# Transposes, scores and selection of the first three token chunks moved into the last two steps of a delta-rule stage

## The chip, the cores and the metric

One NeuronCore of a Trainium2 chip runs the whole program. The time is device microseconds of one execution; a kernel's time is the median of its runs. TensorE is called PE here, VectorE DVE, ScalarE ACT, GpSimd POOL, and SyncE, which issues the transfers, SP. PE's loads of a stationary operand (PEld) overlap its products. A product of two f32 operands is counted twice in the profile (x32 for 16), a f32 transpose once.

## The reference

One decoder block on x of 4 sequences by 512 tokens by 512 features, in three parts, each with a layer norm and a residual:

```
x = x + delta_rule(layernorm(x))        # 16 heads, keys of 96, values of 192, gated output, product with Wo
x = x + set_attention(layernorm(x))     # below
x = x + ffn(layernorm(x))               # 2048 wide, ternary weights, rows quantized to 8 bits

def set_attention(h):                   # 64 sets, 2 chosen for each token
    q = h @ W_q.T + b_q
    scores = q @ desc_router.T / sqrt(512)
    scores = where(token_to_sets allows the set, scores, -inf)
    vals, idx = top_k(scores, 2)
    weights = softmax of the two, at their places, 0 elsewhere
    return weights @ ctx_2048           # (tokens, 64) by (64, 512) of the sequence
```

## The kernel before

x stays in SBUF as 16 tiles of 128 tokens by 512: tile `i * CH + c` is chunk c (of `CH` = 4) of sequence i (of `B` = 4). Three stages follow each other, each a block of five instruction streams, one for an engine; the next block starts when all five have ended. Order within an engine is the order of the code, and semaphores tie the engines together (`past` and `wait_ge` wait, `then_inc` counts).

**The delta stage** (`stage_delta_rule`) runs steps n from -2 to 64. Step n does the recurrence of head n // 4, chunk n % 4, for all four sequences, and beside it the projections of step n + 2, the inverse of a triangular matrix for n + 1 and the output product with Wo of step n - 1, which `add_x` on DVE adds to x. So the last head's chunk 0 of x is final in step 61, chunk 1 in step 62, chunk 2 in step 63, chunk 3 in step 64. Step 63 has no projection and no inverse left to run, and step 64 has only the outputs: POOL's norm factor `rn`, DVE's `gated`, ACT's `high` and DVE's `low` f16 parts, PE's `turn_output` (L926), ACT's `read_onT`, PE's `output` (L944) and DVE's `add_x` (L1500). `token_stats` on DVE (L1511, L1514) takes mean and variance of a final chunk: chunks 0 and 1 in step 62, 2 in step 63, 3 in step 64. In step 63 PE starts with `y_16` (L850), which waits for the inverse's transfer from DRAM; `y_32`, `x_32` and `y_join` (L881) build the inverse further, and `gates` and the pairs of L913 end it.

**The sets stage** (`stage_sets_and_ffn`) folds the norm and W_q into `M` (512 by 64) beforehand, so a chunk's scores are x transposed, times `M`, scaled by the row's `rstd`, plus a mask `cb`. For a chunk c: `turn(c)` on PE makes 16 transposes (L1775), `copies(c)` on ACT moves them to SBUF (L1886), `scores(c)` on PE makes 16 products (L1782), `select(c)` on DVE finds the two best sets by max and index search and marks them as `first` and `second` (L1972 to L1987), `exponential(c)` on ACT and the last two lines of `select` (L1989, L1991) give the share `w0` of the best; POOL's `sum_weights(c)` builds the weights, PE's `turn_weights(c)` (L1789) transposes them and `outputs(c)` (L1800) multiplies them by the context; `finish(c)` on DVE adds to x and takes the statistics of the FFN's norm. PE has all turns and scores ahead of `outputs(0)`; DVE has `select(0)`, `select(1)`, `finish(0)`, `select(2)`, `finish(1)`, `select(3)`, `finish(2)`, `norm(0)`, `finish(3)`, with the first quantize inside the last. Then the FFN runs over 16 tiles. SP issues the loads of the context, of the biases and of the three FFN weights (6 MB) at the start of this stage, and later small rows `grow` made from the gate bias.

## Time and profile before

| what | us |
|---|---|
| median of 3 runs (2432.44 to 2437.48) | 2435.1 |
| the profiled execution's own time | 2445.16 |
| its span in the trace | 2443.3 |
| PE busy | 2331.3 (95%) |
| DVE busy | 2117.5 (87%) |
| ACT busy | 1429.3 (58%) |
| POOL busy | 1068.5 (44%) |
| sets stage begins (first PE transpose) | 2177.80 |
| FFN begins (first transpose of a quantized tile) | 2232.30 |

Shares of busy time are means over stages with different limits. A row of a timeline gives start, duration, engine, line, operation, output and inputs, count, and in brackets the idle time before it with what ended it. The granted clock (PEclk) is a share of 2.4 GHz: 1.00 is 2.4 GHz and 0.50 is 1.2 GHz.

### The profile page before, as it was taken

Reading aid. Unit: us, or ns where it says so; the run is one execution under the profiler, and the core shown is the slowest. Engines: PE = TensorE matmul, PEld = TensorE weight load, DVE = VectorE, ACT = ScalarE, POOL = GpSimd, SP = SyncE. Lnnn points to the kernel's source line nnn. Section 1 sums busy time; section 2 is a strip of 40 time slices with the busy share of each in tenths; the row PEclk is TensorE's granted clock in tenths of the full one; section 3 lists DMA queues with packets and bytes.
Section 4 is the critical chain, followed back from the end, with each engine's and each line's share of the span. In section 5 each row is a group of like instructions: output and inputs, shape, how many; then the busy total and the mean of one; then the engine's idle time right before and its main releaser. Section 6 shows DMA issues by size and latency. Waiting matters only on the chain. (4 is left out here: it accounts for less than half of the span.)

```text
span 2443.3 us, 55402 instructions
## 1 busy us (share of the span) xinstructions
PE 2331.3 (95%) x19896; PEld 1650.2 (68%) x19896; DVE 2117.5 (87%) x4579; ACT 1429.3 (58%) x3891; POOL 1068.5 (44%) x1543
## 2 busy tenths in 40 slices
PE   5899999999999999999999999999999999778999
PEld 3677767777776767676767676777777776663554
DVE  8899999999998989999989999999898989548786
ACT  5466666666565656666666666665555555332665
POOL 3534354444434354535334544444443435214564
PEclk8899999999999999999989999999999999788999
DMA  5211122222221112222212222221111111030000
GB/s 138 58 35 50 47 54 52 54 52 54 52 54 37 51 45 63 60 63 61 56 35 57 63 60 63 61 63 37 37 34 33 21 33 22 16 122 13 22 23 27
DMA packets 289390, 120.76 MB, mean 49 GB/s; under 512 B 211510, under 2 KB 267094, under 8 KB 288604
## 3 DMA queue, kind: packets, MB, share of 16 engines
q1 hardware_dynamic: 289116, 117.21, 18.5%
q8 instruction: 159, 2.61, 0.4%
q14 instruction: 115, 0.94, 0.1%
HBM read 85.42 MB, written 31.74 MB: 48 GB/s over the span
## 5 line engine op out<-in xcount | busy, mean ns | idle before, releaser
L1322 DVE SCALAR_TENSOR_TENSOR d_y<-bank,d_cw,d_y 128x508 f32<-128x508 f32 (+2 forms) x576 | 422.3, 733 | 10.9 <-ACT d_y L1091 5.4
L710 POOL TENSOR_TENSOR d_V<-d_tok,d_kinv 128x640 f32<-128x640 f32 (+1 forms) x128 | 131.8, 1050 | 347.9 <-issue 335.5
L726 POOL TENSOR_SCALAR d_ms<-d_sso 128x4 f32<-128x4 f32 x64 | 14.6, 228 | 565.9 <-ACT d_junk L1229 565.9
L1500 DVE SCALAR_TENSOR_TENSOR x<-bank,x 128x512 f32<-128x512 f32 x256 | 173.4, 677 | 46.0 <-PE bank L944 45.9
L1091 ACT ACTIVATE d_y<-bank,d_cw 128x512 f32<-128x512 f32 x192 | 131.3, 684 | 93.1 <-PE bank L783 90.7
L1214 ACT ACTIVATE d_thg<-bank 128x384 f32<-128x384 f32 x128 | 62.3, 487 | 209.8 <-PE bank L901 209.8
L1486 DVE SCALAR_TENSOR_TENSOR d_on<-d_O,d_rn,d_gate 128x192 f32<-128x192 f32 x256 | 160.8, 687 | 1.5 <-POOL d_rn L731 1.5
L748 POOL TENSOR_SCALAR d_K<-d_tok,d_Em 128x96 f32<-128x96 f32 x256 | 148.4, 596 | 0.0
L1140 ACT ACTIVATE d_tok<-bank 128x384 f32<-128x384 f32 x256 | 125.7, 491 | 34.9 <-PE bank L803 31.0
L1098 ACT ACTIVATE d_th<-d_y 128x512 f32<-128x512 f32 x192 | 121.7, 634 | 38.0 <-DVE d_y L1328 29.6
L675 POOL TENSOR_TENSOR d_Gm<-cst,gh 128x512 f16<-128x512 f32 x128 | 141.3, 1124 | 0.1
L1343 DVE SCALAR_TENSOR_TENSOR d_yv<-d_th,d_y 128x512 f32<-128x512 f32 x128 | 94.6, 739 | 52.1 <-ACT d_th L1098 44.6
L944 PE MATMUL bank<-d_wo1h,d_onT 128*128 128x512 f16 x384 | 127.7, 387 | 7.8 <-ACT d_onT L1241 7.8
L944 PE MATMUL bank<-d_wo0h,d_onT 128*128 128x512 f16 x384 | 124.7, 379 | 4.1 <-ACT d_onT L1241 4.1
L901 PE MATMUL bank<-d_wgh,hhi 128*128 128x192 f16 x1024 | 126.3, 246 | 0.0
L901 PE MATMUL bank<-d_wgl,hhi 128*128 128x192 f16 x1024 | 126.3, 246 | 0.0
L901 PE MATMUL bank<-d_wgh,hlo 128*128 128x192 f16 x1024 | 126.3, 246 | 0.0
L1229 ACT ACTIVATE d_junk<-d_O 128x192 f32<-128x192 f32 x256 | 89.6, 351 | 54.5 <-DVE d_O L1446 40.4
L1219 ACT ACTIVATE d_Dl<-bank 128x384 f32<-128x384 f32 x128 | 62.9, 492 | 93.9 <-PE bank L913 93.9
L913 PE MATMUL bank<-d_V,d_XT 128*128 128x192 f32 x512 | 108.4, 334 | 5.5 <-DVE x L1500 5.5
L756 POOL TENSOR_SCALAR d_epsq<-d_ss 128x4 f32<-128x4 f32 x64 | 23.7, 371 | 204.2 <-ACT d_sq L1192 204.2
L1752 POOL TENSOR_TENSOR f_zv<-f_zv,f_zg 128x512 f32<-128x512 f32 x64 | 84.7, 1325 | 54.5 <-ACT f_zg L1927 33.3
(313 smaller groups left out, 7145.9 us busy)
## 6 DMA issues: line engine op xcount, KB each, us to landing
lt_blocks<-d_LT SPq DMA_DIRECT2D x64, 256.0 KB, 2.8
d_fw<-turned_gate_w SPq DMA_DIRECT2D x32, 256.0 KB, 3.1
d_XT<-x_blocks SPq DMA_DIRECT2D x128, 64.0 KB, 2.4
d_X<-x_blocks SPq DMA_DIRECT2D x128, 64.0 KB, 2.4
d_fw<-turned_val_w SPq DMA_DIRECT2D x32, 256.0 KB, 3.1
d_fw<-turned_out_w SPq DMA_DIRECT2D x32, 256.0 KB, 2.9
d_st<-in_L_attn_Wg_dram SPq DMA_DIRECT2D x16, 384.0 KB, 4.1
ternary<-d_ft SPq DMA_DIRECT2D x48, 128.0 KB, 2.1
```

What stands on the lines that cost most here:

```text
L675: nc.gpsimd.tensor_tensor(Gm[:, w, :, :], over(U, 1, B), over(gh[:, w, n, :], 2, P), ALU.mult).then_inc(s["Gm_ready"], 1)
L710: last = nc.gpsimd.tensor_tensor(V[q][:, :, lo:hi], tok[q][:, :, at:at + hi - lo], over(kinv[:, :], 2, hi - lo), ALU.mult)
L748: nc.gpsimd.tensor_scalar(K2[:, i, :], tok[st.p][:, i, K_AT:K_AT + DK], Em[st.p][:, i, P - 1:P], None, ALU.mult).then_inc(s["K2_ready"], 1)
L901: last = nc.tensor.matmul(bank[(4, 7)[pair]][:, i * DV:(i + 1) * DV], x[:, k, tile * P:(tile + 1) * P], wg[w][:, k, :], start=(e == 0), st ...
L913: last = nc.tensor.matmul(bank[at][0:rows, i * DV:(i + 1) * DV], lhsT(e), rhs(e), start=True, stop=True)
L944: last = nc.tensor.matmul(bank[(4, 7, 6, 5)[i]][:, :], o, w, start=(e == 0), stop=(e == len(terms) - 1))
L1091: nc.scalar.activation(y[(st.p + j) % 2][:, :, :].rearrange("p b t -> p (b t)"), bank[(st.p + j) % 2][:, :], ACT.Copy, scale=cw[:, ds(st.k ...
L1098: nc.scalar.activation(th[:, :, :], y[(st.p + j) % 2][:, :, :], ACT.Tanh).then_inc(s["tanh_done"], 1)
L1140: nc.scalar.activation(tok[st.pm][:, i, :], bank[2][:, 0:QKV], ACT.Copy).then_inc(s["tok_read"], 1)
L1322: nc.vector.scalar_tensor_tensor(out=yy[:, :, tap:], in0=pp[:, :, 0:P - tap], scalar=cw[:, ds(st.kp, 1), t, 3 - tap], in1=yy[:, :, tap:], ...
L1486: nc.vector.scalar_tensor_tensor(out=on[:, i, :], in0=O[:, i, :], scalar=rn[:, i:i + 1], in1=gate[:, i, :], op0=ALU.mult, op1=ALU.mult).th ...
L1500: nc.vector.scalar_tensor_tensor(out=xs, in0=bank[(4, 7, 6, 5)[i]][:, :], scalar=1.0 / (SO * SW), in1=xs, op0=ALU.mult, op1=ALU.add).then_ ...
```

## The change

Chunks 0, 1 and 2 have their transposes, copies and scores made in the delta stage, and chunks 0 and 1 their selection, share and weights too. The sets stage keeps chunk 3 whole and the selection of chunk 2. The transposed x lies in the delta stage's `wa` tiles, which no projection reads any more, the selection's small tiles in `st` and `y`. On PE, `turn_x(0)` opens step 63, `set_scores(0)` stands ahead of `y_join`, `turn_x(1)` ahead of `turn_output`; step 64 begins with `set_scores(1)` and `turn_x(2)` and ends with `set_scores(2)`. On DVE, `select(0)` follows the statistics of step 63, `share(0)` and `select(1)` open step 64, `share(1)` ends it. In the sets stage DVE has `select(2)`, the gate-bias operations, `finish(0)`, `share(2)`, `select(3)`, `finish(1)`, `share(3)`, `finish(2)`. `outputs(0)` waits for the gate bias as well as the context, since both loads count on one semaphore now. Other signals are renamed or joined (`cums_done` and `eg_ready` of the delta stage, `gb_in`, `rows_out`) to free semaphores.

On PE, from the end of `x_32` to `turn_output` in step 63, before (`d_` are tiles of the delta stage, bank a PSUM bank):

```order
L874 MATMUL bank<-d_XT,d_Y 64x32 x2
L881 MATMUL bank<-d_X,d_LT 64x64 x4
L913 MATMUL bank<-d_S,d_qT 128x192 x2
L887 MATMUL bank<-d_XT,d_YJ 64x64 x4
L913 MATMUL bank<-d_S,d_qT 128x192 x2
L926 MATMUL bank<-d_idh,d_ohl 128x128 x12
```

and at the same place now (the `wa` tiles hold the transposed x):

```order
L948 MATMUL bank<-d_XT,d_Y 64x32 x2
L1042 MATMUL bank<-M,d_wa0h 128x64 x4
L1042 MATMUL bank<-M,d_wa0l 128x64 x4
L1042 MATMUL bank<-M,d_wa1h 128x64 x4
L1042 MATMUL bank<-M,d_wa1l 128x64 x4
L955 MATMUL bank<-d_X,d_LT 64x64 x4
L987 MATMUL bank<-d_S,d_qT 128x192 x2
L961 MATMUL bank<-d_XT,d_YJ 64x64 x4
L987 MATMUL bank<-d_S,d_qT 128x192 x2
L1028 MATMUL bank<-cst,x 128x128 x16
L1000 MATMUL bank<-d_idh,d_ohl 128x128 x12
```

The scores of chunk 0 stand ahead of the joining product, and the transposes of chunk 1 ahead of those of the outputs.

On DVE, from the last state operation of step 63 to the low parts of step 64, before:

```order
L1477 MEMSET d_S 96x384 x2
L1435 SCALAR_TENSOR_TENSOR d_gate<-d_thg,bank 128x384
L1486 SCALAR_TENSOR_TENSOR d_on<-d_O,d_rn,d_gate 128x192 x4
L1494 TENSOR_TENSOR d_ohl<-d_on,d_ohl 128x4x128
L1495 TENSOR_TENSOR d_ohl<-d_on,d_ohl 128x4x64
```

and now, up to the gated outputs:

```order
L1561 SCALAR_TENSOR_TENSOR d_gate<-d_thg,bank 128x384
L469 TENSOR_SCALAR d_st<-d_st 128x4
L471 RECIPROCAL w<-d_st 128x4
L448 SCALAR_TENSOR_TENSOR d_st<-bank,set_rstd,cb 128x64 x4
L452 MAX d_st<-d_st 128x8 x4
L454 TENSOR_TENSOR d_st<-d_st 128x4
L456 MAX_INDEX d_st<-d_st 128x8 x4
L458 CAST d_st<-d_st 128x8
L462 TENSOR_TENSOR d_y<-cst,d_st 128x256
L463 TENSOR_TENSOR d_y<-cst,d_st 128x256
L1612 SCALAR_TENSOR_TENSOR d_on<-d_O,d_rn,d_gate 128x192 x4
```

The share of chunk 0 and the whole selection of chunk 1 stand between the gate of step 63 and the gated outputs of step 64.

On PE at the start of the sets stage, before:

```order
L1775 MATMUL bank<-cst,x 128x128 x32
L1782 MATMUL bank<-M,s_xT 128x64 x16
L1775 MATMUL bank<-cst,x 128x128 x16
L1782 MATMUL bank<-M,s_xT 128x64 x16
L1775 MATMUL bank<-cst,x 128x128 x16
L1782 MATMUL bank<-M,s_xT 128x64 x16
L1789 MATMUL bank<-cst,s_wt 64x128 x4
L1782 MATMUL bank<-M,s_xT 128x64 x16
L1800 MATMUL bank<-s_ctxs,s_wT 128x512 x4
```

and now:

```order
L1901 MATMUL bank<-cst,x 128x128 x16
L1915 MATMUL bank<-cst,wt 64x128 x4
L1908 MATMUL bank<-M,s_xT 128x64 x16
L1926 MATMUL bank<-s_ctxs,s_wT 128x512 x4
```

Three of four groups of transposes and three of four groups of score products have left the stretch ahead of the first output products.

The diff, cut to its core:

```diff
+def select_set(nc, v, s, c, scores, rstd, cb, iota, tiles):
...
+    v.wait_ge(s["rstd_ready"], c + 1)
+    v.wait_ge(s["sc_done"], B * c + B)
+    for i in range(B):
+        nc.vector.scalar_tensor_tensor(out=score[:, i, :], in0=scores[:, i * NSET:(i + 1) * NSET], scalar=rstd[:, c, i:i + 1],
+                                       in1=cb[:, c, :], op0=ALU.mult, op1=ALU.add).then_inc(s["scored"], 1)
...
+def set_share(nc, v, s, c, eg, den, w0):
...
+    v.wait_ge(s["eg_ready"], c + 1)
+    nc.vector.tensor_scalar(den, eg, 1.0, None, ALU.add).then_inc(s["w0_ready"], 1)
...
+def set_scale(nc, pool, s, c, smv, var, rstd, half):
...
+def set_weights(nc, pool, s, c, eg, first, second, wt):
...
+        xT = [tile[:, :, :].rearrange("p k n -> p (k n)").bitcast(F32)[:, 0:D] for pair in wa for tile in pair]
...
+                if n >= NS - 1:
+                    for at in (0, 1) if n == NS - 1 else (2,):
+                        past(pool, "aggr", B * at + B)
+                        set_scale(nc, pool, ss_, at, smv, set_var, set_rstd, mhalf)
+                if n == NS:
+                    for at in range(2):
+                        t = chosen(at)
+                        set_weights(nc, pool, ss_, at, t["eg"], t["first"][0], t["second"][0], wt)
...
+            def turn_x(at):
+                past(pe, "tail_done", 3 * NS)
+                past(pe, "x_added", B * (NS - 3 + at))
+                for i in range(B):
+                    if B * at + i > 1:
+                        pe.wait_ge(ss_["xT_ready"], B * at + i - 1)
+                    for k in range(KC):
+                        last = nc.tensor.transpose(bank[i % 2][:, k * P:(k + 1) * P], x_sb[:, i * CH + at, k * P:(k + 1) * P], ident)
+                    last.then_inc(ss_["xT_done"], 1)
+
+            def set_scores(at):
+                if at == 0:
+                    past(pe, "tok_read", B * NS)
+                    past(pe, "S_ready", B * NS)
+                elif at == 1:
+                    pe.wait_ge(ss_["scored"], B)
+                else:
+                    past(pe, "x_added", B * NS)
+                for i in range(B):
+                    pe.wait_ge(ss_["xT_ready"], B * at + i + 1)
...
+                if n == NS - 1:
+                    turn_x(0)
+                if n == NS:
+                    set_scores(1)
+                    turn_x(2)
...
+                    if n == NS:
+                        set_scores(2)
                     return
...
+                if n == NS - 1:
+                    set_scores(0)
                 y_join(st)
...
                 turn(3)
+                if n == NS - 1:
+                    turn_x(1)
...
+                if n == NS - 1:
+                    copies(0)
+                if n == NS:
+                    exponential(0)
+                    copies(2)
...
+                                 (T_, lambda: tokens(st, 3)), (n == NS - 1, lambda: copies(1)), (O_, lambda: read_onT(0)), (O_, lambda: read_onT(1)), (n == NS, lambda: exponential(1)),
...
+                if n == NS:
+                    share(0)
+                    select(1)
...
+                                 (O_, lambda: add_x(2)), rec(11), (O_, lambda: add_x(3)), (n >= NS - 2, token_stats), (n == NS - 1, lambda: select(0)), (n == NS, lambda: share(1)), rec(12), (P_, lambda: conv(st, 2, 2)),
...
                 if c == 0:
-                    pe.wait_ge(s["ctx_in"], 16)
+                    pe.wait_ge(s["ctx_in"], 32)
                     pe.wait_ge(s["xT_ready"], NT)
...
-            turn(0)
-            turn(1)
-            scores(0)
-            turn(2)
-            scores(1)
             turn(3)
-            scores(2)
             turn_weights(0)
             scores(3)
             outputs(0)
...
+            select(2)
             nc.vector.reciprocal(gr[:, :], gam[:, 0:1]).then_inc(s["part_done"], 1)
...
-            select(0)
-            select(1)
             finish(0)
-            select(2)
+            share(2)
+            select(3)
             finish(1)
+            share(3)
...
-            select(3)
             finish(2)
```

## Rows read from the trace of the kernel before

**Rows 1.** Windows by stage: busy time of each engine, PEclk, DMA share, GB/s.

```profile
2177.80:2202.33 24.53, 24.53 (x199) 23.90 (x200) 8.22 (x51) 9.36 (x19) 9.61 (x16) 0.93 0.90 334
2202.33:2232.30 29.97, 22.79 (x42) 8.44 (x41) 29.52 (x96) 4.39 (x8) 7.45 (x14) 0.68 0.00 1
```

**Rows 2.** The chain that ended last, sets stage: start, duration, what.

```profile
2177.80 5.35 PE bank L1775 x32
2183.14 3.52 PE bank L1782 x32
2186.67 1.75 PE bank L1775 x16
...
2201.17 1.93 PE bank L1800 x4
...
2221.53 1.07 PE bank L1789 x4
...
2223.27 7.19 PE bank L1800 x8
2230.46 1.84 issue
```

**Rows 3.** Timeline of DVE in the sets stage: start, duration, instruction, wait before.

```profile
2202.33 1.54 DVE L1999 SCALAR_TENSOR_TENSOR x<-bank,s_w,x 128x512 f32<-128x512 f32 x2 [3.54 <-PE bank L1800]
...
2207.76 0.83 DVE L1972 SCALAR_TENSOR_TENSOR s_score<-bank,s_rstd,cb 128x64 f32<-128x64 f32 x4
...
2211.01 0.16 DVE L1989 TENSOR_SCALAR s_den<-s_eg 128x4 f32<-128x4 f32 x1
...
2211.30 1.40 DVE L1999 SCALAR_TENSOR_TENSOR x<-bank,s_w,x 128x512 f32<-128x512 f32 x2
...
2220.12 1.39 DVE L1999 SCALAR_TENSOR_TENSOR x<-bank,s_w,x 128x512 f32<-128x512 f32 x2
...
2231.79 0.41 DVE L2064 TENSOR_SCALAR f_hq<-f_hr 128x512 bf16<-128x512 f32 x1
```

**Rows 4.** Timeline of PE, steps 63 and 64 of the delta stage.

```profile
2125.83 1.06 PE L850 MATMUL bank<-d_X,d_LT 64*64 64x32 f32 x16 [4.78 <-DMA d_X<-x_blocks]
...
2137.96 1.11 PE L881 MATMUL bank<-d_X,d_LT 128*64 128x64 f32 x8 [0.96 <-ACT d_XT L1175]
...
2144.84 0.50 PE L944 MATMUL bank<-d_wo1h,d_onT 128*128 128x512 f16 x1 [1.62 <-ACT d_onT L1241]
...
2156.17 1.49 PE L913 MATMUL bank<-d_Dl,d_PT 128*128 128x192 f32 x8
2164.35 1.46 PE L926 MATMUL bank<-d_idh,d_ohl 128*128 128x128 f16 x12 [6.68 <-DVE d_ohl L1495]
```

**Rows 5.** Timeline of ACT: the copies of one chunk's transposes.

```profile
2187.15 2.07 ACT L1886 ACTIVATE s_xT<-bank 128x512 f32<-128x512 f32 x4 [3.32 <-PE bank L1775]
```

**Rows 6.** Windows of a few microseconds or less: the granted clock (PEclk).

```profile
2124.00:2126.00 2.00, 0.17 (x4) 0.17 (x5) 0.00 (x0) 0.00 (x0) 1.28 (x3) 0.63 0.29 66
2141.50:2142.00 0.50, 0.50 (x4) 0.38 (x4) 0.00 (x0) 0.26 (x1) 0.00 (x0) 0.92 0.00 0
2146.00:2148.00 2.00, 2.00 (x6) 0.74 (x5) 0.69 (x1) 0.00 (x0) 0.00 (x0) 0.50 0.00 0
2182.50:2183.00 0.50, 0.50 (x7) 0.50 (x6) 0.00 (x0) 0.28 (x2) 0.50 (x2) 0.96 1.07 370
```

**Rows 7.** Timeline of DVE in step 64.

```profile
2160.95 1.41 DVE L1486 SCALAR_TENSOR_TENSOR d_on<-d_O,d_rn,d_gate 128x192 f32<-128x192 f32 x4 [1.47 <-POOL d_rn L731]
...
2174.12 0.69 DVE L1500 SCALAR_TENSOR_TENSOR x<-bank,x 128x512 f32<-128x512 f32 x1 [0.39 <-PE bank L944]
...
2177.11 0.36 DVE L1514 BATCH_NORM_AGGREGATE smv<-d_fw 128x2 f32<-128x6 f32 x4
```

**Rows 8.** DMA issues in the sets stage: KB, us from issue to landing.

```profile
s_ctxs<-in_ctx_dram SPq DMA_DIRECT2D x1, 512.0 KB, 6.1
...
gate_rows<-s_gpart SPq DMA_DIRECT2D x1, 12.0 KB, 18.3
```

More of the change, by code:

```diff
@@ L437 @@
+def set_weights(nc, pool, s, c, eg, first, second, wt):
+    pool.wait_ge(s["eg_ready"], c + 1)
+    pool.wait_ge(s["hit_ready"], 2 * c + 2)
+    nc.gpsimd.tensor_tensor(second, second, over(eg, 2, NSET), ALU.mult).then_inc(s["wt_ready"], 1)
+    pool.wait_ge(s["wt_ready"], 2 * c + 1)
+    nc.gpsimd.tensor_tensor(wt[:, c, :, :], first, second, ALU.add).then_inc(s["wt_ready"], 1)
 class Step:
@@ L992, in step @@
                         nc.tensor.matmul(bank[3][:, 0:NS * B], U, g_all, start=True, stop=True)
-                        nc.tensor.matmul(bank[3][:, NS * B:], ones[:, :], g_all, start=True, stop=True).then_inc(s["cums_done"], 1)
+                        nc.tensor.matmul(bank[3][:, NS * B:], ones[:, :], g_all, start=True, stop=True).then_inc(s["set_done"], 1)
                         pe.wait_ge(s["set_read"], 1)
@@ L1057, in step @@
                 if n == 0:
-                    pe.wait_ge(s["set_read"], 2)
+                    pe.wait_ge(s["set_read"], 4)
                 gates(st, 0)
@@ L1286, in step, with copies, exponential @@
                 if n == 0:
-                    a.wait_ge(s["eg_ready"], 2)
+                    a.wait_ge(s["set_read"], 3)
+                def copies(at):
+                    for i in range(B):
+                        a.wait_ge(ss_["xT_done"], B * at + i + 1)
+                        if at:
+                            a.wait_ge(ss_["sc_done"], B * (at - 1) + i + 1)
+                        nc.scalar.activation(xT[i], bank[i % 2][:, :], ACT.Copy).then_inc(ss_["xT_ready"], 1)
+                def exponential(at):
+                    a.wait_ge(ss_["gap_ready"], at + 1)
+                    nc.scalar.activation(chosen(at)["eg"], chosen(at)["gap"], ACT.Exp).then_inc(ss_["eg_ready"], 1)
+                if n == NS - 1:
[3 more added lines that the diff above has]
+                    copies(2)
                 P_, T_, R_, O_ = st.project, st.turn, st.recur, st.output
@@ L1662, in stage_sets_and_ffn @@
         ffn = {name: fsem(name) for name in f_names}
-        stored = [fsem(f"stored{p}") for p in range(2)]
+        stored = keep["stored"]
         block = ctx.enter_context(nc.Block())
@@ L1898, in _ @@
             a.wait_ge(s["made"], 1)
-            copies(0)
-            copies(1)
-            copies(2)
-            exponential(0)
             copies(3)
             weights(0)
-            for c in range(1, CH):
-                exponential(c)
-                weights(c)
+            exponential(2)
+            weights(1)
+            exponential(3)
+            weights(2)
+            weights(3)
             def round_h(t):
```

165 lines of the change are left out of this document (88 added, 77 removed).

## The prediction

> **What bounds the kernel now.** I read the windows by stage first, then the chain of work that ended last, then the timelines of DVE and PE where the chain passes. Only two stretches are touched: the end of the delta stage (steps 63 and 64, from 2121.05 us) and the sets stage (from 2177.80 us). In the sets stage the bound changes hands. Up to 2202.33 PE is busy in all of 24.53 us and DVE in 8.22 of them; from there to 2232.30 DVE works 29.52 of 29.97 us [rows 1]. The chain shows what PE does in the first part: a chunk's 16 transposes take 1.75 us, its 16 score products (counted x32) 3.52 us, the first 32 transposes 5.35 us, and only at 2201.17 does the first output product start. The chain then runs through DVE and comes back to PE for the last four output products, 7.19 us, and a wait of 1.84 us [rows 2]. That wait ends when DVE has quantized the first FFN tile at 2231.79. From the first add to there DVE runs `finish(0)` in 5.43 us, a selection with its share in 3.54 (the share begins at 2211.01, so 0.29 of them, and 3.25 the selection), `finish(1)` and the next selection in 8.82 (so 5.28 is a `finish`), and 11.67 from `finish(2)` to the quantize [rows 3]. The FFN behind it is not changed, so the change is worth what this quantize moves.
>
> The end of the delta stage is one dependent chain with gaps on PE. In step 63 PE waits 4.78 us for the transferred inverse, 0.96 for ACT before the joining product at 2137.96, and 1.62 for the turned outputs at 2144.84; after its last product (2156.17 plus 1.49, so 2157.66) it is empty for 6.68 us [rows 4].
>
> **What is lost in the delta stage**, one moved piece after the other.
>
> `turn_x(0)`: 16 transposes, 1.75 us [rows 2], stand where PE waits 4.78 us [rows 4]; the pauses for ACT's copies (four in 2.07 us [rows 5]) fit there too. Cost 0; without that cover 1.75 us or more.
>
> `set_scores(0)`: 3.52 us [rows 2] ahead of the joining product, of which a wait of 0.96 us covers that much [rows 4]. At the full clock 2.6 us are left. But PE stood at half here: granted 0.63 in 2124 to 2126, and back at full only in 2141.5 to 2142 [rows 6]. At half, the scores take 7.04 and 6.1 us are left. If the clock comes back where it did, scores that start at 2137.0 do 2.25 us of their work in 4.5 us and the other 1.27 at full: 5.8, less 0.96 is 4.8 us; the four product groups behind them, which filled 2137.96 to 2142.39 mostly at half, then run at full and give back 1.8. I take 3.0.
>
> `turn_x(1)`: four groups of 0.44 us on two banks, the last two each waiting for a copy of 0.52 us [rows 2, 5]: about 2.5 us. ACT has the last copies in its queue before it may read the turned outputs, so the 1.62 us wait stays behind them. Bounds 1.75 (copies hidden) and 4.3 (transposes at half).
>
> `select(0)` on DVE: 3.25 us [rows 3] ahead of the gate of step 63. It holds that step's outputs back by some 0.9 us against PE's last product, but the next item waits longer, for PE, so 0; 0.9 if that cover goes.
>
> `set_scores(1)` and `select(1)`: this is the new wait. Before, the gated outputs of the last chunk start at 2160.95, released by POOL [rows 7], 3.29 us after PE's last product. Now DVE has `select(1)` queued ahead of them, and its scores start on PE only when that product ends: 3.52, plus about 0.2 for the handover, plus 3.25 is 6.95 us. Behind it wait the gated outputs, ACT's high part, DVE's low part, PE's transposes and the last output products, all serial. Loss 3.66 us; 7.2 if the scores run at half; not much below 3.5, since both pieces are serial. `turn_x(2)` and its copies end before ACT is wanted for the high part; POOL's new work stands behind the norm that DVE needs or in its idle stretches; the two exponentials meet an idle ACT: 0.
>
> `set_scores(2)`: may start after the last add (2174.12 plus 0.69) and takes 3.52 us, to 2178.4. DVE's statistics ended near 2177.5 [rows 7] and the stage changed at 2177.80. Loss 1.0, bound 4.5 at half.
>
> Sum: 3.0 + 2.5 + 0 + 3.66 + 1.0 = 10.2 us later at the stage change.
>
> **What is gained in the sets stage**, counted from its start (2177.80 before). PE now has 16 transposes (1.75), 4 small ones (1.07 at half, so about 0.5) and 16 score products (3.52): done at 5.8. `outputs(0)` also waits for the context and the gate bias, 6.1 us after their issue at the start [rows 8]: it starts at 6.3 instead of 23.37, and the first add, 1.16 behind it, comes at 7.45 instead of 24.53. `select(2)` and the gate-bias operations end on DVE by 7.3 and are hidden. From the add on, DVE has 5.43 + 0.29 + 3.25 + 5.28 + 0.29 + 11.67, one selection less than before, so by DVE alone the quantize comes at 33.7. PE must keep up: two output products took 1.93 us at full, so four are under 3.9; four at half took 7.19, with 1.74 from the turning of their weights to their start [rows 2]. With the first two groups at full and the last two at half, as in the trace, `outputs(2)` follows the first add of `finish(1)`, 17.2 to 24.4, and the last group runs 26.2 to 33.4. The quantize came 1.33 after that group's end (2230.46 to 2231.79), so at 34.8; before, at 53.99. Gain 19.15; 20.3 with PE at full throughout.
>
> The FFN's weights don't stop this. The DMA share is 0.90 up to 2202.33 and 0.00 behind it [rows 1], so the large transfers end by 24.5; the last small ones follow the 18.3 us of `gate_rows` [rows 8], issued near 7.3 as before, so near 28. The FFN now wants them at about 37.
>
> **Net:** 10.2 lost and 19.15 gained is 9.0 us faster. The profiled execution's own time is 2445.16 us (span 2443.3 and 1.9 around it), so 2436.2 in its terms. It stands 10.06 above the median of the runs shown, so 2426.1 against 2435.1, rounded to 2426.
>
> **A rule weighed.** From 2177.80 to 2183.14 PE did nothing but f32 transposes [rows 2], and in 2182.5 to 2183 the granted clock was back at 0.96 [rows 6]: transposes count as work for the clock here. The Trainium skill ("TensorE: Matmul & The Clock Gate", section on PE-mode transpose) says that transposes don't bring the full clock. By that rule `turn_x(0)` could not hold the clock over the gap before 2125.83 and the sum would stay at 2426; by the row it can, and the sum would be that of (a).
>
> **Rivals.** (a) The clock holds through step 63, since `turn_x(0)` fills 1.75 us of the 4.78. From 2125.83 to 2142.39 PE works 16.56 us less gaps of some 1.4, so 15.1, mostly at half. At full that is some 7.7, plus 3.52 of scores and 1.1 of waits for ACT: 12.3, so 4.2 earlier in spite of the scores. The outputs, at 0.50 in 2146 to 2148 [rows 6], gain 1.8 at full. Step 63 costs 2.5 - 4.2 - 1.8 = -3.5 instead of +5.5: 2417. Against: the transposes end some 2.5 us before the transfer lands, and the products that follow are small.
> (b) PE falls to half already in `outputs(0)`. Then groups of 7.19 with 1.74 between them start at 6.3, the last ends at 40.3, the quantize comes at 41.6 and the gain is 12.4: 2433. If it falls in `outputs(1)`, the gain is 16.2: 2429. For: from 2202.33 to 2232.30, with little but these products on PE, the clock stood at 0.68 on average [rows 1]. Against: two groups ran at full there.
> (c) Slower: PE stays at half through steps 63, 64 and the sets stage. The delta stage then loses 6.1 + 4.3 + 7.2 + 4.5 = 22.1, and `outputs(0)` starts 5.2 later than in (b), a gain of 7.2: 14.9 slower, 2450. It decides once the half clock holds in both stretches. Against: in both, the clock came back while the work went on [rows 6].
> (d) The change doesn't do what it says: `outputs` or the FFN turn out to wait for something else than PE's queue, a transfer for one, and the gain only pays the losses: 2435.
>
> **How the numbers follow.** Forecast 0.54, (a) 0.25, (b) 0.14, (c) 0.03, (d) 0.04. The forecast's own range is 2421 to 2430, from the bounds of `set_scores(0)`, of `turn_x(1)` and of the gain. Eight times in ten takes most of (a) and the near half of (b): 2416 to 2432. A measurement of this kernel can tell about 0.2%, 4.9 us, from no change, so faster means below 2430.2: nearly all of the forecast and of (a) and some of (b), 0.82. Within 0.2%: 0.14. Slower: 0.04.
>
> **What would show it.** The stage should start about 10 us later than 2177.80, with the gated outputs of step 64 released by DVE's own selection instead of POOL. In the sets stage the first add should come about 7.5 us after the start and the quantize about 35, with one selection between `finish(0)` and `finish(1)` and none behind. The forecast is wrong if the stage starts hardly later (the clock, rival a), if `outputs` take 7 us from the first group on (b), or if the FFN's first products wait for a transfer (d).

## The result, and the profile after

The changed kernel takes 2425.92 us (median of 13 runs) where the kernel before takes 2435.1; the ratio is 0.9963, 95% interval 0.9951 to 0.9975. That is 0.37% faster, and more than the 0.2% that can be told from no change.

The two profiled executions can't be subtracted as a whole: 2427.59 and 2445.16 us of own time lie 17.6 apart, but the transferred inverse of step 63 already arrives at 2115.88 instead of 2125.83, 9.95 us sooner, and PE's products with `d_K` in step 62, ahead of all the work that was moved, start at 2107.90 instead of 2119.51. In the traces of the experiments, which do the same work up to there, that point lies anywhere from 2106.37 to 2118.63. So both traces are read in stretches that begin at a common point: the first product of the inverse's step (`y_16`), PE's last product of step 63, the stage change, the first add, the quantize.

| stretch | before | after | difference | forecast |
|---|---|---|---|---|
| `y_16` to the end of PE's last product of step 63 | 31.83 | 37.71 | +5.88 | +5.5 |
| from there to the gated outputs of step 64 | 3.29 | 7.46 | +4.17 | +3.66 |
| from there to the stage change | 16.85 | 18.21 | +1.36 | +1.0 |
| stage change to the quantize | 53.99 | 33.74 | -20.25 | -19.15 |
| quantize to the end of the span | 211.51 | 212.80 | +1.29 | 0 |

Sum: 7.55 us faster in the two traces, 9.2 in the medians.

Timeline of PE in steps 63 and 64 of the changed kernel, which answers to [rows 4] (start, duration, instruction, count, idle time before with what ended it):

```profile
2115.88 0.66 PE L924 MATMUL bank<-d_X,d_LT 64*64 64x32 f32 x16 [2.50 <-DMA d_X<-x_blocks]
...
2125.19 1.97 PE L1042 MATMUL bank<-M,d_wa0h 128*128 128x64 f32 x8
...
2132.21 1.12 PE L955 MATMUL bank<-d_X,d_LT 128*64 128x64 f32 x8
...
2137.32 3.04 PE L1028 MATMUL bank<-cst,x 128*128 128x128 f32 x16
2140.20 0.83 PE L1000 MATMUL bank<-d_idh,d_ohl 128*128 128x128 f16 x12
...
2152.10 1.49 PE L987 MATMUL bank<-d_Dl,d_PT 128*128 128x192 f32 x8
...
2164.43 1.46 PE L1000 MATMUL bank<-d_idh,d_ohl 128*128 128x128 f16 x12 [5.05 <-DVE d_ohl L1621]
```

`turn_x(0)` fits in the wait: 2.50 us of it are left where 4.78 stood. `set_scores(0)` begins at 2125.19 and the joining product at 2132.21, so it takes 7.02 us. `turn_x(1)` stands right ahead of the turned outputs.

Windows of the same stretch (PE, PEld, DVE, ACT and POOL busy, granted clock, DMA share, GB/s), which answer to [rows 6]:

```profile
2116.00:2118.00 2.00, 2.00 (x39) 1.84 (x40) 0.76 (x3) 0.00 (x0) 0.32 (x1) 1.00 0.00 0
2118.00:2120.00 2.00, 2.00 (x27) 1.94 (x24) 0.41 (x1) 0.87 (x4) 0.00 (x0) 0.54 0.00 0
...
2126.00:2128.00 2.00, 2.00 (x11) 2.00 (x11) 0.93 (x2) 1.01 (x2) 0.00 (x0) 0.50 0.00 0
2137.00:2138.00 1.00, 1.00 (x6) 0.91 (x6) 0.00 (x0) 0.37 (x2) 0.00 (x0) 0.50 0.00 0
2138.50:2139.00 0.50, 0.50 (x4) 0.27 (x2) 0.00 (x0) 0.50 (x1) 0.00 (x0) 0.85 0.00 0
```

The clock is full for the first products of the inverse's step, falls to half in 2118 to 2120 though PE is busy, stays there through all of `set_scores(0)`, and comes back in `turn_x(1)`, too late for anything but the output products.

Timelines of DVE and POOL in step 64, which answer to [rows 7]:

```profile
2157.23 0.86 DVE L448 SCALAR_TENSOR_TENSOR d_st<-bank,set_rstd,cb 128x64 f32<-128x64 f32 x4 [0.60 <-PE bank L1042]
...
2159.84 0.42 DVE L462 TENSOR_TENSOR d_y<-cst,d_st 128x256 f32<-128x256 f32 x1
2160.18 0.95 DVE L463 TENSOR_TENSOR d_y<-cst,d_st 128x256 f32<-128x256 f32 x1
2161.05 1.39 DVE L1612 SCALAR_TENSOR_TENSOR d_on<-d_O,d_rn,d_gate 128x192 f32<-128x192 f32 x4
```

```profile
2156.82 1.02 POOL L797 TENSOR_TENSOR d_rn<-d_ms,d_mhalf 128x4 f32<-128x4 f32 x1
...
2159.86 0.99 POOL L488 TENSOR_TENSOR wt<-d_y 128x256 f32<-128x256 f32 x1
```

POOL's norm factor is there at 2157.84, but the gated outputs start at 2161.05 with no idle time ahead of them: `select(1)` holds them.

The chain that ended last in the sets stage (start, duration, what), which answers to [rows 2]:

```profile
2179.26 1.94 PE bank L1901 x16
...
2181.64 3.52 PE bank L1908 x32
2185.16 1.93 PE bank L1926 x4
...
2196.17 6.66 PE bank L1926 x8
...
2204.50 7.19 PE bank L1926 x8
```

Windows of that stage, split at the first add, which answer to [rows 1], and DVE's first add and first quantize, which answer to [rows 3]:

```profile
2179.26:2186.32 7.06, 7.06 (x55) 6.43 (x56) 4.27 (x27) 2.61 (x6) 4.79 (x8) 1.00 0.82 240
2186.32:2213.41 27.09, 22.12 (x42) 8.11 (x40) 26.39 (x76) 4.18 (x7) 6.08 (x12) 0.69 0.59 239
```

```profile
2186.32 1.54 DVE L2096 SCALAR_TENSOR_TENSOR x<-bank,w,x 128x512 f32<-128x512 f32 x2 [1.07 <-PE bank L1926]
...
2213.00 0.41 DVE L2162 TENSOR_SCALAR f_hq<-f_hr 128x512 bf16<-128x512 f32 x1
```

PE's lead is down from 24.53 us to 7.06. From the first add on DVE works 26.39 of 27.09 us, and the output products beside it fall to half from `outputs(2)` on, as before.

### The profile page after: what moved, and what is told of

Its sections match the earlier page's. It is cut to its first block and busy times, and to the rows that moved or that the text cites. A ratio compares the mean times of both kernels' runs of the same rounds, so it can differ in the third digit from the quotient of the medians.

```text
span 2425.8 us, 55383 instructions
## 1 busy us (share of the span) xinstructions
PE 2325.0 (96%) x19873; PEld 1646.8 (68%) x19896; DVE 2117.5 (87%) x4579; ACT 1426.9 (59%) x3891; POOL 1066.2 (44%) x1543
```

## The experiments

All ran against the kernel before, and the ratios are to it; the changed kernel's own is 0.9963. Runs of one kernel lie up to 26 us apart, so what an edit does is read in the stretch that it touches. The table gives four stretches of each profiled execution, counted from the end of PE's products with `d_K` in step 62.

| kernel | to PE's last product of step 63 | to the stage change | to the first add | to the quantize | ratio, 95% interval |
|---|---|---|---|---|---|
| before | 36.61 | 20.14 | 24.53 | 29.46 | |
| changed | 42.81 | 25.67 | 7.06 | 26.68 | 0.9963 (0.9951 to 0.9975) |
| late select | 45.38 | 21.57 | 7.05 | 27.18 | 0.9955 (0.9938 to 0.9972) |
| and late copies | 42.45 | 22.19 | 7.06 | 26.83 | 0.9961 (0.9948 to 0.9974) |
| scores in the wait | 34.68 | 24.57 | 7.05 | 27.18 | 0.9932 (0.9919 to 0.9945) |
| filler of 8 | 43.22 | 25.76 | 7.05 | 26.60 | 0.9970 (0.9949 to 0.9991) |
| filler of 14 | 39.47 | 25.73 | 7.05 | 26.65 | 0.9927 (0.9906 to 0.9948) |
| scores in the wait, split turn | 31.27 | 25.07 | 7.05 | 27.37 | 0.9910 (0.9890 to 0.9929) |
| chunk 2 back | 45.31 | 23.79 | 14.30 | 26.91 | 0.9988 (0.9971 to 1.0005) |
| outputs first | 44.88 | 24.81 | 6.12 | 39.39 | 1.0001 (0.9987 to 1.0016) |
| outputs first, filled | 44.98 | 24.86 | 6.11 | 26.80 | 0.9964 (0.9950 to 0.9978) |
| all moves | 31.14 | 21.85 | 6.31 | 39.60 | 0.9937 (0.9916 to 0.9957) |
| all but outputs | 30.99 | 22.03 | 7.05 | 27.41 | 0.9900 (0.9878 to 0.9921) |
| filled everywhere | 30.53 | 19.53 | 6.11 | 26.80 | 0.9879 (0.9860 to 0.9899) |

A stretch varies from trace to trace as well. Five of these kernels have the changed kernel's code up to the end of step 63 (late select, late copies, chunk 2 back, and both with outputs first), and with the changed kernel they spread from 42.45 to 45.38 us in the first stretch: in two of the six the first product group of the inverse's step took 0.66 us, at full clock, and in four 1.06 or 1.07, at half.

### Is it select(1) that holds step 64?

On DVE, `select(1)` goes behind the low parts:

```diff
                 if n == NS:
                     share(0)
-                    select(1)
...
-                                 ... (O_, low), (P_, lambda: conv(st, 1, 1)), ...
+                                 ... (O_, low), (n == NS, lambda: select(1)), (P_, lambda: conv(st, 1, 1)), ...
```

> Theory (a new wait): in the changed kernel the gated outputs of step 64 wait for DVE's select(1), 7.62 us after PE's last product of step 63 instead of 3.29. With select(1) put behind DVE's low parts, the gated outputs start on POOL's norm factor again, about 3.3 us after that product, and select(1) fits in the 4 us in which DVE waits for the first output product. ACT has the four copies of chunk 2 ahead of the high part, which then sets the pace at about 2160.0 in the changed kernel's times (2.5 us earlier than its 2162.47). The sets stage starts about 2.5 us sooner: 2423.5. Rival (the selection is not what holds step 64, its late start is PE's scores and the clock): no change, 2426; or select(1), moved, holds the first add back instead and at least 1 us of the 2.5 is lost again.

DVE in step 64 of that kernel:

```profile
2161.51 1.41 DVE L1612 SCALAR_TENSOR_TENSOR d_on<-d_O,d_rn,d_gate 128x192 f32<-128x192 f32 x4 [1.25 <-POOL d_rn L797]
...
2168.30 0.42 DVE L463 TENSOR_TENSOR d_y<-cst,d_st 128x256 f32<-128x256 f32 x1
2170.08 0.69 DVE L1626 SCALAR_TENSOR_TENSOR x<-bank,x 128x512 f32<-128x512 f32 x1 [1.36 <-PE bank L1018]
```

The releaser is POOL again, and the selection ends 1.36 us before the first add needs DVE. From PE's last product to the stage change it takes 21.57 us instead of 25.67; 1.5 of these 4.1 us are the turned outputs and output products, which had more of the full clock in this run, so the move itself is worth 2.6, where 2.5 was expected. (The turned outputs took 0.84 us instead of 1.46 behind a wait of 2.48 us instead of 5.05, so part of the 1.5 may be the move's too; that is not settled.) The gated outputs start 4.28 us behind PE's last product and not the 3.3 expected: `select(0)`, which stands ahead of DVE's gate and `d_O` in step 63, delays ACT's squares and so POOL's norm factor by 1.0 us. With `select(1)` in front that was hidden. In the time of the whole kernel they don't show: 0.9955 and 0.9963 have overlapping intervals, and step 63 took 2.6 us longer in the profiled run.

The second kernel of this kind also puts two of chunk 2's four copies behind the high part:

```diff
                 if n == NS:
                     exponential(0)
-                    copies(2)
+                    copies(2, (0, 1))
...
-                                 ... (O_, high), ...
+                                 ... (O_, high), (n == NS, lambda: copies(2, (2, 3))), ...
```

> As the run before, and on ACT only two of chunk 2's four copies stay ahead of the high part. Theory: the high part starts as the gated outputs end, so from PE's last product of step 63 to the first turned output of step 64 it takes about 0.6 us less than with the four copies in front, 3.1 us less than in the changed kernel: 2422.8. Rival (ACT's copies don't stand in the way): the same as the run before.

The high part starts 1.44 us behind the gated outputs instead of 2.04, the 0.6 that was expected. Then 0.24 is lost again, on DVE and POOL:

```profile
2160.88 0.93 DVE L1620 TENSOR_TENSOR d_ohl<-d_on,d_ohl 128x512 f16<-128x512 f32 x1 [0.91 <-ACT d_ohl L1344]
```

```profile
2160.54 0.72 POOL L488 TENSOR_TENSOR wt<-d_y 128x256 f32<-128x256 f32 x1
```

The low part takes 0.69 us elsewhere and 0.93 here, where POOL's last operation of `set_weights(0)` runs beside it. Again the stretch is 3.5 us shorter and the whole kernel's time (0.9961) can't tell it.

### Where do the losses of step 63 come from?

`set_scores(0)` goes from ahead of the joining product to right behind `turn_x(0)`, into the wait for the transferred inverse:

```diff
                 if n == NS - 1:
                     turn_x(0)
+                    set_scores(0)
...
-                if n == NS - 1:
-                    set_scores(0)
                 y_join(st)
```

> set_scores(0) stands right behind turn_x(0), in the wait for the transferred inverse, instead of ahead of the joining product. Theory (set_scores(0) costs 4 us because it runs at half clock in a dense part of the chain, 7.02 us): in the wait it runs at the full clock in 3.5 us, of which the 2.5 us that PE waits there cover most; from the first product of the inverse's step to the joining product it takes about 9 to 12.1 us instead of 16.33, and that first product starts about 1 us later: 3 to 6 us sooner in all, 2420 to 2423. Rival (the clock of step 63 is at half whatever stands there, and the wait was no cover since the transfer lands as PE gets there): the scores cost 3.5 us or more ahead of the inverse and save 7.0 behind it, at most 3 us sooner; or, if the transfer's landing moves with PE's earlier work, no gain at all: 2426.

PE in that kernel, from the scores to the joining product and up to the turned outputs:

```profile
2121.80 1.00 PE L1042 MATMUL bank<-M,d_wa0h 128*128 128x64 f32 x8
...
2125.41 0.66 PE L924 MATMUL bank<-d_X,d_LT 64*64 64x32 f32 x16
...
2132.85 0.68 PE L955 MATMUL bank<-d_X,d_LT 128*64 128x64 f32 x8 [0.96 <-ACT d_XT L1284]
2133.46 1.64 PE L987 MATMUL bank<-d_S,d_qT 96*128 96x192 f32 x4
...
2137.52 3.33 PE L1028 MATMUL bank<-cst,x 128*128 128x128 f32 x16
```

The scores take 3.6 us at full clock, the inverse's step begins 0.9 us later against the last product of step 62, and from there to the joining product it takes 7.44 us: less than the 9 to 12 expected, and less than the 12.13 before, where no scores stood there at all. So it is the clock that makes this stretch long. In time: 0.9932, the interval wholly below the changed kernel's.

To see whether the work in the wait or the scores' new place counts, filler was put into the wait and nothing moved: products whose result nobody reads.

```diff
                 if n == NS - 1:
                     turn_x(0)
+                    for e in range(8):
+                        nc.tensor.matmul(lev[:, :], idh[:, :], hhi[:, 0, 0:512], start=True, stop=True)
```

> As changed, with eight products of 128x512 f16 more, whose result nobody reads, behind turn_x(0) in the wait for the transferred inverse: 1.75 us of dense work at the full clock, and nothing moved. Theory (the losses of step 63 are the half clock, which comes as PE stands idle in that wait): the stretch from the first product of the inverse's step to the joining product, with set_scores(0) in it, falls from 16.33 us to about 11 (7.44 as with the scores in the wait, and 3.52 for the scores at full): 2420.5. Rival (the scores' place counts, not the clock; the filler is only more work): 16.3 us as before or more, 2426.

It came out as the rival has it: 16.18 us, 0.9970. But PE still stood idle for 0.94 us ahead of the inverse's step. The next kernel has `range(14)`:

> As the run with the filler, but 14 products instead of eight: they last 3.0 us, past the transfer's landing, so that PE has no idle time (0.94 us with eight) between the transposes and the inverse's step. Theory (it is idle time of PE just ahead of the small products that brings the half clock): the stretch from the first product of the inverse's step to the joining product falls from 16.2 us to about 11, the first product starts 0.3 to 0.6 us later: 4.5 us faster than the changed kernel. Rival (the clock falls in the small products themselves; the scores helped by being moved out from there and by chance): 16 us again.

```profile
2119.32 3.19 PE L1052 MATMUL bank<-hhi,d_idh 128*128 128x512 f16 x14
2123.39 0.66 PE L924 MATMUL bank<-d_X,d_LT 64*64 64x32 f32 x16 [0.89 <-DMA d_X<-x_blocks]
...
2129.80 1.10 PE L1042 MATMUL bank<-M,d_wa0h 128*128 128x64 f32 x8
...
2131.66 1.92 PE L1042 MATMUL bank<-M,d_wa1h 128*128 128x64 f32 x8
```

Now 11.82 us, about the 11 expected, with the scores where the change has them: the first half of them at full, the second at half. In time 0.9927, 0.36% or 8.8 us below the changed kernel by more work alone. That is more than the 4.5 us expected and than the 3.3 that the profiled run's first stretch shows; at 2430.73 it was the slowest of the six, four of which lay at 2415 to 2417, so no trace shows where the rest is gained. With the scores where they were, it is the clock that makes the stretch shorter, so the scores' place matters because of it. What brings the clock down in this step is not shown. The idle time that the theory names was not taken away (0.89 us), and the clock fell in this run too, only later: some 8 us behind the first product, where it fell after 2.5 us with eight products. PE came out of step 62 at full clock in this run (1.54 us for the products with `d_K`, 2.60 with eight) and reached the wait sooner. That alone doesn't hold the clock: late copies and both kernels with outputs first had the same 1.54 and no filler, and took 16.49 to 18.12 us. Why 0.9 us of idle time let the clock fall so much sooner after eight products than after 14 stays open.

With the scores in the wait, `turn_x(1)` was cut in two: groups 0 and 1 where PE waits for ACT ahead of the joining product, with their copies in an idle stretch of ACT, groups 2 and 3 where all four stood:

```diff
+                if n == NS - 1:
+                    turn_x(1, (0, 1))
                 y_join(st)
...
-                    turn_x(1)
+                    turn_x(1, (2, 3))
...
-                                 (R_, copy_yj), (R_, lambda: read_qs(0)), ... (n == NS - 1, lambda: copies(1)), ...
+                                 (R_, copy_yj), (n == NS - 1, lambda: copies(1, (0, 1))), (R_, lambda: read_qs(0)), ... (n == NS - 1, lambda: copies(1, (2, 3))), ...
```

> set_scores(0) in the wait as in the run that moved it, and turn_x(1) in two halves: two groups ahead of the joining product, where PE waits 0.96 us for ACT, their copies on ACT where it waits 1.26 us between the joining copy and the first read of the queries; two groups where all four stood. Theory (turn_x(1) costs 2.9 us at half clock because its last copies stand ahead of the turned outputs): the joining product starts at most 0.2 us later, and from there to the turned outputs it takes 6.0 to 6.5 us instead of 7.84: 1.4 to 1.8 us sooner than with the scores alone. Rival (ACT's other reads hold the turned outputs, not the copies): less than 0.5 us.

```profile
2124.12 1.09 PE L1028 MATMUL bank<-cst,x 128*128 128x128 f32 x8
2125.15 0.68 PE L955 MATMUL bank<-d_X,d_LT 128*64 128x64 f32 x8
2125.76 0.92 PE L987 MATMUL bank<-d_S,d_qT 96*128 96x192 f32 x4
...
2128.84 0.83 PE L1000 MATMUL bank<-d_idh,d_ohl 128*128 128x128 f16 x12
```

The joining product stands 7.44 us behind the first product of the inverse's step again, and from it to the turned outputs it takes 3.69 us instead of 7.84, more than twice the gain expected: the transposes now fill the idle time ahead of the joining product, and the clock, which fell right there in the run before (0.92 against 1.64 for the same four products), holds to the end of the step. 0.9910.

### What is the bound in the sets stage?

Chunk 2 goes back: its transposes, copies and scores leave step 64, and the sets stage makes them ahead of those of chunk 3.

```diff
                 if n == NS:
                     set_scores(1)
-                    turn_x(2)
...
-                    if n == NS:
-                        set_scores(2)
...
+            turn(2)
             turn(3)
+            scores(2)
             turn_weights(0)
             scores(3)
```

> Transposes, copies and scores of chunk 2 go back from step 64 to the sets stage, ahead of those of chunk 3; everything else as changed. Theory (what PE does ahead of the first output product sets the sets stage, and DVE the rest): the first add comes 5.3 us later after the stage's start (1.75 for the transposes, 3.52 for the scores), about 12.3 instead of 7.06; the stage starts about 1.4 us sooner, as the scores of chunk 2 stood alone at the end of step 64 while its transposes were covered; the stretch from first add to quantize stays at about 26.7. Net 3.9 us slower than the changed kernel: 2430. Rival (the sets stage is held by the context's transfer or by DVE's selections and not by PE's prefix): the first add comes less than 2 us later, and the kernel stays at 2425 to 2426.

```profile
2183.11 5.35 PE L1899 MATMUL bank<-cst,x 128*128 128x128 f32 x32 [3.98 <-PEq L535]
...
2195.87 3.70 PE L1924 MATMUL bank<-s_ctxs,s_wT 64*128 64x512 f32 x8
```

The first add comes 14.30 us after the stage's start, 7.24 later and not 5.3: two chunks' transposes take 5.35 us, as in [rows 2], since the second chunk's wait for ACT's copies, so one more costs 3.4 and not 1.75. From there to the quantize nothing changes (26.91), and step 64 gets 1.88 shorter. That is 5.6 us slower instead of 3.9, and the medians give 0.9988. The kind is as expected, the size is not: one chunk in front of the first output product is worth 7 us.

Next, `outputs(0)` ahead of `scores(3)`, which it doesn't need:

```diff
             turn_weights(0)
-            scores(3)
             outputs(0)
+            scores(3)
```

> In the sets stage outputs(0) stands ahead of the 16 score products of chunk 3, everything else as changed. Theory (PE's prefix sets the first add, and DVE alone everything behind it): outputs(0) no longer waits for the 3.6 us of scores(3) but for the context and the gate bias, 4.4 us after the stage's start: the first add comes 1.2 to 1.8 us sooner, at 5.3 to 5.9 instead of 7.06, and the quantize, 26.7 behind the first add, as much sooner: about 32.2 after the stage's start instead of 33.74, 2424.4. Rival (PE's half clock in outputs(2) and outputs(3) sets the quantize, not DVE): the stretch from first add to quantize grows by what the first add gains, and nothing is won: 2426.

```profile
2179.94 1.94 PE L1901 MATMUL bank<-cst,x 128*128 128x128 f32 x16 [0.33 <-PEq L535]
...
2184.83 5.85 PE L1926 MATMUL bank<-s_ctxs,s_wT 64*128 64x512 f32 x8 [2.52 <-DMA s_gb<-in_L_ffn_gate_b_dram]
2190.61 7.09 PE L1908 MATMUL bank<-M,s_xT 128*128 128x64 f32 x32
...
2216.95 7.19 PE L1926 MATMUL bank<-s_ctxs,s_wT 64*128 64x512 f32 x8 [0.68 <-ACT s_wT L2014]
```

A window of that run (PE, PEld, DVE, ACT and POOL busy, granted clock, DMA share, GB/s):

```profile
2190.00:2195.00 5.00, 5.00 (x22) 4.39 (x21) 2.82 (x10) 0.00 (x0) 1.27 (x2) 0.50 1.03 439
```

The first add does come 0.94 us sooner, but the quantize 11.8 later, 45.51 after the stage's start: PE waits 2.52 us for the gate bias, the clock falls inside `outputs(0)` (5.85 us; such a group takes 3.70 at full and 7.19 at half), and the scores and all three other groups of outputs run at half. Then PE is the bound, and DVE waits for it. The theory fell; this is the rival (b) of the prediction, started by an edit. To tell the idle time from the outputs themselves, three products that nobody reads fill it:

```diff
             turn_weights(0)
+            for i in range(3):
+                nc.tensor.matmul(bank[7][:, :], ident, x_sb[:, i * CH + 3, :], start=True, stop=True)
             outputs(0)
             scores(3)
```

> As the run with outputs(0) ahead of scores(3), and three products of 128x512 f32, whose result nobody reads, in the 2.52 us in which PE waits there for the gate bias and the context. Theory (that idle time costs the clock, and the rest follows): outputs(0) at the full clock in 3.7 us, scores(3) in 3.6, the second half of the outputs at half as in the changed kernel; the quantize 32.5 to 34 us after the stage's start instead of 45.51. Rival (output products with 64 rows can't hold the clock, and only the scores ahead of them carried it): outputs(0) falls to half in its first half, and the quantize stays at 43 to 46.

```profile
2182.97 2.74 PE L1931 MATMUL bank<-x,cst 128*128 128x512 f32 x6
2185.64 3.70 PE L1926 MATMUL bank<-s_ctxs,s_wT 64*128 64x512 f32 x8
...
2204.04 3.70 PE L1926 MATMUL bank<-s_ctxs,s_wT 64*128 64x512 f32 x8 [0.68 <-ACT s_wT L2016]
2214.18 0.58 PE L1946 MATMUL bank<-f_idb,f_hq 128*128 128x128 bf16 x4 [6.44 <-DVE f_hq L2164]
```

With the idle time filled every group of outputs runs at full, more than was expected, and the quantize is at 32.91. The idle time was the cause. The same run settles the bound: with all outputs at full the stretch from first add to quantize is 26.80 us, with the last two groups slowed it is 26.68 in the changed kernel, where DVE waits only 0.35 us for the last group. So DVE sets it in both. Where the second group slows too (4.68 us in the kernel with all but outputs) it is 27.41, and with all four slowed 39.39.

### Do the moves add up?

One kernel with all of them (late select and copies, scores in the wait, split turn, outputs first without filler), and one without the last:

> All the moves in one kernel: select(1) behind the low parts, two of chunk 2's copies behind the high part, set_scores(0) in the wait, turn_x(1) in two halves, outputs(0) ahead of scores(3). Theory (the pieces lie on different stretches of one chain and add up): about 7.5 for the scores, 3.5 for the selection and the copies, 1.5 for the halves and 1.5 for the outputs less what the clock's phase gives or takes: 12 to 14 us below the changed kernel, 2412 to 2414. Rival (PE falls to half clock elsewhere as the chain gets shorter, and takes back half): 2418 to 2420.

> The run with all the moves, less one: scores(3) stands ahead of outputs(0) again, as in the changed kernel. Theory (the moves of the delta stage add up, and only outputs(0) ahead of scores(3) spoiled the sum, since PE then stands idle ahead of outputs(0) and all output products run at half clock): the delta stage as with all the moves (52.99 us from the end of step 62's last product to the stage's start), the sets stage as in the changed kernel (33.7 to 34.4 from its start to the quantize): 86.7 to 87.4 from that product to the quantize against 102.22, so 15 us below the changed kernel, 2411. Rival (the sets stage falls to half clock because it is reached sooner, not because of the order in it): the quantize comes 45 us after the stage's start again, and the kernel is at 2422.

All moves gave 0.9937. The delta stage has become 15.5 us shorter (52.99 from step 62's last product to the stage change, against 68.48), and the sets stage gives most of that back, with 39.60 us behind the first add. With `scores(3)` back in front that is 27.41, 87.48 us in all against 102.22, and the kernel takes 2410.36 us, ratio 0.9900.

The last kernel has all moves, the filler ahead of `outputs(0)`, and filler in step 64: nine products behind `turn_x(2)` and five between the turned outputs and the output products.

```diff
                 if n == NS:
                     set_scores(1)
                     turn_x(2)
+                    for e in range(9):
+                        nc.tensor.matmul(lev[:, :], idh[:, :], hhi[:, 0, 0:512], start=True, stop=True)
...
                         turn_output(st, 1)
+                        for e in range(5 if n == NS else 0):
+                            nc.tensor.matmul(lev[:, :], idh[:, :], hhi[:, 0, 0:512], start=True, stop=True)
                         for i in range(B):
                             output(st, i)
```

> The run with all moves of the delta stage, outputs(0) ahead of scores(3) with the three products that fill its wait, and filler in step 64 too: nine products of 128x512 f16 behind turn_x(2), where PE waits 2.14 us, and five between the turned outputs and the output products, where it waits 1.2; nobody reads their results. Theory (idle time of PE brings the half clock, and it can be filled at no cost): the output products of step 64 all run at full (4.3 us instead of 6.7 with half of them at half), the sets stage starts 1.5 to 2.4 us sooner after them, and the quantize comes 33 us after its start instead of 34.46: 84 from the end of step 62's last product to the quantize instead of 87.48, 2407. Rival (the filler stands in the way of the turned outputs, or the clock is lost all the same): no gain, 2410, or up to 2 us slower.

```profile
2153.68 2.11 PE L1056 MATMUL bank<-hhi,d_idh 128*128 128x512 f16 x9
2155.97 0.84 PE L1000 MATMUL bank<-d_idh,d_ohl 128*128 128x128 f16 x12 [0.18 <-DVE d_ohl L1626]
...
2158.19 0.39 PE L1018 MATMUL bank<-d_wo1h,d_onT 128*128 128x512 f16 x1 [0.30 <-ACT d_onT L1356]
```

The output products of step 64 start at full (0.39 us for one, where the changed kernel has 0.61) and stay there; from the first of them to the stage change it takes 9.39 us, where the run without filler has 11.54. In all 82.97 us to the quantize. The ratio, 0.9879, is the lowest; its interval overlaps with that of 0.9900, so that the filler's last 4.5 us are shown in the stretches and not in the median.

## Why the prediction was right in its time and where its steps missed

The forecast was 2426.0 us with a range of 2416 to 2432; measured 2425.92. The two ends of the mechanism are shown: what is lost is lost in steps 63 and 64 (11.41 us, forecast 10.2), and what is gained is the wait for PE's lead (20.25, forecast 19.15). In the traces' own times the stage starts only 1.46 us later (2179.26 against 2177.80), which the prediction had named as a sign against it; the 11.41 show once both are counted from `y_16`. By its steps:

- **`turn_x(0)`, 0.** As forecast: 2.50 us of the wait are left. In this trace the first 2 us of the inverse's step also had the full clock; in four of the five other traces with the same code up to there they had not, so that can't be counted on.
- **`set_scores(0)`, 3.0.** About right by two errors and some luck. It was taken as 4.8 at a clock that comes back on the way, less 1.8 given back by the products behind it. The clock did not come back: the stretch to the joining product grew by 4.20, and the four product groups behind it took 5.11 instead of 4.43. What was given back came from the output products: 1.68 us from the first of them to the last product. That sums to 3.2. The luck is the trace: in the four where the inverse's step began at half, the whole stretch from `y_16` to PE's last product took 40.08 to 40.27 us instead of 37.71, a loss of some 8.3 for this term and the next where 5.5 was forecast. The kernel before has one trace, so how far its 31.83 varies is not known.
- **`turn_x(1)`, 2.5.** 2.88, begun at half clock, of which 0.20 came back in the shorter wait for the turned outputs.
- **`select(0)`, 0.** Hidden, but only by `select(1)`: with that moved away 1.0 us showed, the 0.9 named for the case that the cover goes.
- **`set_scores(1)` and `select(1)`, 3.66.** The mechanism is shown by the late select; the size was 4.17. The term that was mis-sized is the selection, 3.82 us instead of 3.25: its last operation took 0.95 instead of 0.42 while POOL's `set_weights(0)` ran. The forecast had put POOL's new work in its idle stretches and costed it at nothing, without asking what DVE does there.
- **`set_scores(2)`, 1.0.** 1.36 in its stretch, of which 0.2 came from the output products ahead of it.
- **The gain, 19.15.** 20.25, the forecast's full-clock value. The first add came at 7.06 instead of 7.45. The last output group ended at 2211.69 and DVE waited 0.35 us for it, so PE was just fast enough in spite of its half clock in two groups, and the filled run shows that DVE was the bound.
- **The FFN, nothing.** It took 1.29 us longer, not foreseen. In the traces the stretch behind the quantize varies from 211.1 to 213.2, so one trace can't say that it belongs to the change.

Rival (a), the clock holding through step 63, did not happen in the changed kernel, so its price, 9 us below the forecast, can only be estimated. With the scores in the wait and the split turn the clock does hold: 24.82 us from `y_16` to the last product, or 28.3 with 3.5 for the scores, which is 3.5 less than the 31.83 before, as (a) had it (though half of `turn_x(1)` is hidden there). The kernel with 14 products of filler lies 8.8 below the changed kernel in its median (0.9927 against 0.9963), but its profiled stretch shows 3.3 of them. Rival (b) was real too, though under-priced: 41.6 us to the quantize forecast for half clock from `outputs(0)` on, 45.51 measured with the scores of chunk 3 at half between the groups. In the changed kernel `scores(3)` happens to cover the wait for the gate bias, and without that cover the clock fell. That `outputs(0)` now waits for that load was in the prediction; that the order ahead of it decides on the clock of the whole stage was not.

**The rule weighed** stands against the trace again. From 2137.32 to 2140.20 PE made nothing but the 16 transposes of `turn_x(1)`, and the granted clock rose from 0.50 in 2137 to 2138 to 0.85 in 2138.5 to 2139, after some 12 us of other work without idle time at 0.50. The prediction's own row is the stronger one: PE had stood idle for 3.71 us ahead of those transposes, and the clock went from 0.50 in 2180 to 2182 to 0.96 with nothing else on PE. The Trainium skill ("TensorE: Matmul & The Clock Gate", section on PE-mode transpose) says that transposes don't bring the full clock; here it rises while they run. The same page of the Trainium skill, in its section on HAM oscillation, has a wait for a transfer between groups of products as what costs the clock, and dense work without such waits as the remedy. The two kernels with outputs first agree with it in kind, at a wait shorter than in the page's own example: 45.51 us with 2.52 us of idle time, 32.91 with it filled.

## What to carry to other kernels

Where work can be moved into a wait of TensorE, it may be worth more than the time that it takes: it also decides at what clock the work behind the wait runs, so look at the granted clock of the stretch behind the wait before you choose the place, and in more than one trace: the same code gave 42.45 to 45.38 us here. A piece that is placed ahead of a dependent chain is paid for on every engine whose queue it enters; put it where that engine waits next for the chain (here behind the low parts) and not at the front. And an order that looks idle to change (scores ahead of outputs that don't need them) can be what covers a transfer: ask what would stand there without it.

## What the runs showed of the hardware that was not expected

- A wait of 2.52 us ahead of one group of products was followed by half clock for the next 40 us of the stage, in which PE was busy for most of the time; with 2.74 us of filler in that wait it kept full clock.
- The clock fell in 2118 to 2120 and stayed at half for about 20 us in which PE's rows show hardly a gap (0.47 us the largest), so the clock can stay low under steady work of small products.
- DVE and POOL slow each other: a two-input operation of 128x256 on DVE took 0.95 us beside POOL's `set_weights(0)` and 0.42 alone, POOL's took 0.99 instead of 0.72 (the like operation on DVE that had begun 0.02 us ahead of POOL's kept its 0.42); the low part took 0.93 instead of 0.69 in the run with late copies. The Trainium skill ("SBUF — State Buffer", section "Who interferes with whom") says that a DVE instruction with two inputs in SBUF contends with a GpSimd instruction that reads SBUF; these rows agree.
